# Feed-forward layers of a four-layer hybrid network: tokens grouped by pair of experts, 60 tiles with two experts each

### What does this kernel compute?

```python
x = x + _L0_conv_ref(_gn(x), ...)
x = _L1_conv_ref(x, ...)
t = _to_tokens(x)
t = t + _L2_attn_ref(_ln_t(t), ...)
t = t + _L2_ffn_ref(_ln_t(t), ...)
t = t + _L3_attn_ref(_ln_t(t), ...)
t = t + _L3_ffn_ref(_ln_t(t), ...)
...
def _L2_ffn_ref(x, Wg, bg, W1, b1, W2, b2):      # _L3_ffn_ref is the same
    gate_logits = xf @ Wg + bg                    # 4096 x 8
    top_w, top_i = jax.lax.top_k(gate_logits, 2)
    top_w = jax.nn.softmax(top_w, axis=-1)
    w_dense = jnp.sum(jax.nn.one_hot(top_i, E) * top_w[..., None], axis=1)
    out = jnp.zeros_like(xf)
    for e in range(E):
        h = jax.nn.gelu(xf @ W1[e] + b1[e], approximate=False)
        out = out + w_dense[:, e:e + 1] * (h @ W2[e] + b2[e])
    return out.reshape(B, L, D)
```

### What does the change do?

`phase_ffn` is removed whole (its lines are left out of the diff below) and `phase_moe` comes in its place, for both feed-forward layers. Its first block normalizes all tokens, computes the logits in float32, picks two experts for each token, and counts with triangular and all-ones products how many earlier tokens have the same pair. That gives each token a row in a table `disp` in DRAM, with a region for each of the 28 pairs. Each row holds the normalized token twice, the token, the two gate weights and the token's own number (195 numbers, 780 bytes). GpSimd scatters the rows, 32 indirect DMAs of 128 rows. SyncE writes 128 filler rows behind each pair's tokens. VectorE makes tables that give, for each of 60 tiles, its first row and its two experts. The second block takes the 60 tiles in order: SyncE loads 128 rows and the first weights of the two experts from DRAM, TensorE transposes and multiplies by the two experts, ScalarE applies gelu, VectorE adds bias, weight and residual, GpSimd scatters 128 rows of 64 numbers to their place in DRAM, leaving out the fillers. After the first of the two layers the result is loaded back to `T`. The count of 60 doesn't depend on the data. The first weights are used in float32, not as high and low parts, and aren't loaded or converted at the start.

```diff
+HL_COLS = SECTIONS["l3_v"][1]
+RAW_COLS = SECTIONS["f3_g"][1]
...
+QT = 8
...
+PAIRS2 = E * (E - 1) // 2
+PAY = 3 * C + 3
+G_LO, G_HI, ROW = 3 * C, 3 * C + 1, 3 * C + 2
+CAP = NT * P + P
+FILL = PAIRS2 * CAP
+DISP_ROWS = FILL + P
+LAP = 6
+NTI = 60
+NLAP = NTI // LAP
...
+        phase_moe(nc, Scope(nc), "f2", psum, T, w_raw, weights, prm, ident, mc, disp, t_mid, T)
         phase_small_attention(nc, Scope(nc), sem, "l3", psum, T, shared, W, ident, neg_half, True,
                               prm("bq"), prm("bk"), prm("bv"), None, float(D3) ** -0.5, counts)
-        phase_ffn(nc, sem, "f3", psum, T, shared, W, prm, ident, cst, sel, neg_half, euler, ffn_buffers, out, out_done, counts2)
+        phase_moe(nc, Scope(nc), "f3", psum, T, w_raw, weights, prm, ident, mc, disp,
+                  out.rearrange("p n c -> (p n) c"), None)
...
+def phase_moe(nc, sb, tag, psum, T, w_raw, weights, prm, ident, mc, disp, dest, reload):
 
...
+        @block.sync
+        def _(sp):
+            sp.dma_start(disp[FILL:FILL + P, :], mc["fill"][:, :]).then_inc(s_["filled"], 16)
+            sp.wait_ge(s_["fills"], 1)
+            for a in range(E):
+                for b in range(a + 1, E):
+                    at = sp.value_load(tfill[0:1, a * E + b:a * E + b + 1], min_val=0, max_val=FILL - P)
+                    sp.dma_start(disp[ds(at, P), :], mc["fill"][:, :]).then_inc(s_["filled"], 16)
+
+            sp.wait_ge(s_["filled"], 16 * (PAIRS2 + 1))
+            sp.wait_ge(s_["sent"], 16 * NT)
...
+            def transpose_x(k):
+                pe.wait_ge(s_["xn"], k + 1)
+                need(pe, s_["xtc"], k)
+                for j in range(QT):
+                    last = nc.tensor.transpose(XT8[j // 4][:, j % 4 * P:(j % 4 + 1) * P], dp[:, QT * k + j, 0:2 * C], ident)
...
+            def logits(k):
+                pe.wait_ge(s_["xtc"], k + 1)
+                need(pe, s_["l"], k)
+                for m in range(QT // 2):
+                    for h in range(2):
+                        rows = slice(h * C, (h + 1) * C)
+                        last = nc.tensor.matmul(LG[h][:, m * E:(m + 1) * E], xts[k % 2][rows, (2 * m + h) * P:(2 * m + h + 1) * P],
+                                                w_raw[rows, wg_at:wg_at + E], start=True, stop=True)
...
+            def prefix(k):
+                pe.wait_ge(s_["oh"], k + 1)
+                need(pe, s_["rank"], k)
+                mine = oh[:, quarter(k), :].rearrange("p j g -> p (j g)")
+                nc.tensor.matmul(PF, tri[:, :], mine, start=True, stop=False)
+                for d in range(1, QT):
+                    last = nc.tensor.matmul(PF[:, d * G2:QT * G2], ones[:, :], mine[:, 0:(QT - d) * G2],
+                                            start=False, stop=(d == QT - 1))
+                need(pe, s_["carry"], k + 1)
+                for j in range(QT):
+                    last = nc.tensor.matmul(CNT[:, 0:G2], ones[:, :], oh[:, QT * k + j, :],
+                                            start=(j == 0), stop=(j == QT - 1))
+                last.then_inc(s_["pf"], 1)
...
+            def apply(k):
+                act.wait_ge(s_["nmr"], k + 1)
+                for j in range(QT * k, QT * (k + 1)):
+                    last = nc.scalar.activation(dp[:, j, 0:C], T[:, j, :], ACT.Identity, bias=nmr[:, j:j + 1],
+                                                scale=rstd[:, j:j + 1])
+                last.then_inc(s_["xh"], 1)
+                act.wait_ge(s_["xh"], k + 1)
+                nc.scalar.copy(dp[:, quarter(k), C:2 * C], dp[:, quarter(k), 0:C]).then_inc(s_["xn"], 1)
...
+            def first_max(k, src, mx, r, hot, n):
+
+                q = quarter(k)
+                nc.vector.tensor_reduce(mx[:, q], src[:, q, :], AX, ALU.max).then_inc(s_["top"], 1)
+                dve.wait_ge(s_["top"], n + 1)
+                nc.vector.tensor_tensor(eq[:, q, :], src[:, q, :], per_token(mx[:, q]), ALU.is_equal).then_inc(s_["top"], 1)
+                dve.wait_ge(s_["top"], n + 2)
+                nc.vector.tensor_tensor(eq[:, q, :], eq[:, q, :], rev, ALU.mult).then_inc(s_["top"], 1)
+                dve.wait_ge(s_["top"], n + 3)
+                nc.vector.tensor_reduce(r[:, q], eq[:, q, :], AX, ALU.max).then_inc(s_["top"], 1)
+                dve.wait_ge(s_["top"], n + 4)
+                nc.vector.tensor_tensor(hot[:, q, :], rev, per_token(r[:, q]), ALU.is_equal).then_inc(s_["top"], 1)
+
+            def choose(k):
+                q, n = quarter(k), 11 * k
...
+                dve.wait_ge(s_["l"], k + 1)
+                first_max(k, lg, m1, r1, oh1, n)
+                dve.wait_ge(s_["top"], n + 5)
+                nc.vector.scalar_tensor_tensor(out=lg2[:, q, :], in0=oh1[:, q, :], scalar=-BIG, in1=lg[:, q, :],
+                                               op0=ALU.mult, op1=ALU.add).then_inc(s_["top"], 1)
+                dve.wait_ge(s_["top"], n + 6)
+                first_max(k, lg2, m2, r2, oh2, n + 6)
+                nc.vector.tensor_tensor(dm[:, q], m2[:, q], m1[:, q], ALU.subtract).then_inc(s_["dm"], 1)
...
+            def pair(k):
+
+                q = quarter(k)
+                dve.wait_ge(s_["top"], 11 * (k + 1))
+                nc.vector.tensor_tensor(both[:, q, :], oh1[:, q, :], oh2[:, q, :], ALU.add).then_inc(s_["pair"], 1)
+                nc.vector.tensor_tensor(first[:, q], r1[:, q], r2[:, q], ALU.is_gt).then_inc(s_["gates"], 1)
+                dve.wait_ge(s_["pair"], 2 * k + 1)
+                nc.vector.tensor_tensor(pm[k % 2][:, :, :].rearrange("p j (a b) -> p j a b", a=E),
+                                        both[:, q, :].unsqueeze(3).to_broadcast([P, QT, E, E]),
+                                        both[:, q, :].unsqueeze(2).to_broadcast([P, QT, E, E]), ALU.mult)\
+                    .then_inc(s_["pair"], 1)
+                dve.wait_ge(s_["pair"], 2 * k + 2)
+                nc.vector.tensor_tensor(oh[:, q, :], pm[k % 2][:, :, :],
+                                        mc["upper"][:, :].unsqueeze(1).to_broadcast([P, QT, G2]), ALU.mult)\
+                    .then_inc(s_["oh"], 1)
...
+            def place(k):
+
+                q = quarter(k)
+                dve.wait_ge(s_["pf"], k + 1)
+                dve.wait_ge(s_["carry"], k + 1)
+                pmk = pm[k % 2][:, :, :]
+                nc.vector.tensor_tensor(pmk, PF.rearrange("p (j g) -> p j g", g=G2),
+                                        carry[:, k, :].unsqueeze(1).to_broadcast([P, QT, G2]), ALU.add)\
+                    .then_inc(s_["rank"], 1)
+                nc.vector.tensor_tensor(carry[:, k + 1, :], CNT[:, 0:G2], carry[:, k, :], ALU.add).then_inc(s_["carry"], 1)
+                dve.wait_ge(s_["rank"], k + 1)
+                nc.vector.tensor_tensor(pmk, pmk, oh[:, q, :].bitcast(F32), ALU.mult).then_inc(s_["fr"], 1)
+                dve.wait_ge(s_["fr"], 2 * k + 1)
+                nc.vector.tensor_reduce(slotf[:, q], pmk, AX, ALU.add).then_inc(s_["fr"], 1)
+                dve.wait_ge(s_["fr"], 2 * k + 2)
+                nc.vector.tensor_copy(slot[:, q], slotf[:, q]).then_inc(s_["slot"], 1)
...
+            for k in range(NQ):
+                if k + 1 < NQ:
+                    minus_mean(k + 1)
+                choose(k)
+                pair(k)
+                if k + 2 < NQ:
+                    stats(k + 2)
+                gates(k)
+                place(k)
...
+            nc.vector.tensor_copy(tfill[:, :], carry[0:1, NQ, :]).then_inc(s_["fills"], 1)
...
+            for e, src in enumerate((lo, hi)):
+                nc.vector.tensor_scalar(tsp[:, :, 1 + e], src, float(HID), None, ALU.mult)
+                nc.vector.tensor_scalar(tpe[:, :, e], src, float(HB * C), None, ALU.mult)
+                nc.vector.tensor_scalar(tact[:, :, e], src, float(HB), None, ALU.mult)
+                last = nc.vector.tensor_scalar(tdve[:, :, e], src, float(C), None, ALU.mult)
+            last.then_inc(s_["tabs"], 1)
...
+            for k in range(NQ):
+                pool.wait_ge(s_["slot"], k + 1)
+                pool.wait_ge(s_["gates"], 8 * (k + 1))
+                pool.wait_ge(s_["tcp"], k + 1)
+                pool.wait_ge(s_["xn"], k + 1)
+                for j in range(QT * k, QT * (k + 1)):
+                    if k + 2 < NQ and j == QT * k + 2:
+                        inverse(k + 2)
+                    nc.gpsimd.indirect_dma_start(out=disp, out_offset=bass.IndirectOffsetOnAxis(ap=slot[:, j:j + 1], axis=0),
+                                                 in_=dp[:, j, :], in_offset=None).then_inc(s_["sent"], 16)
+            pool.wait_ge(s_["sent"], 16 * NT)
+
...
+    H = [[bank[2 * p], bank[2 * p + 1]] for p in range(2)]
+    TX = bank[4]
+    YY = [bank[5], bank[6]]
+
+    with nc.Block() as block:
+        @block.sync
+        def _(sp):
+            def step(i, lap, u):
+                need(sp, sc[u], 16 * lap)
+                at = sp.value_load(tsp[0:1, ds(i, 1), 0], min_val=0, max_val=FILL)
```

(200 more changed lines are left out.)

389 lines of the change are left out of this document (176 added, 213 removed).

### Where does the old version spend its time?

One profiled execution on the slowest core, in us unless ns is written; L12 is line 12 of the kernel. 1 busy time (PEld: TensorE's weight loads), 2 busy tenths in 40 slices (PEclk: granted clock), 3 DMA queues, 4 the chain that ended last, 5 costly groups with the idle time before them and its releaser, 6 DMA issues. The chain is left out here.

```text
span 848.5 us, 14412 instructions
## 1 busy us (share of the span) xinstructions
PE 731.6 (86%) x4116; PEld 463.1 (55%) x4116; DVE 523.1 (62%) x1672; ACT 512.7 (60%) x1328; POOL 217.2 (26%) x405
## 2 busy tenths in 40 slices
PE   0629895897799999999589999999599399999997
PEld 0218784896566666666345545553489345544553
DVE  3578995487577777876435555542598445555542
ACT  0515552475588888888256666666377266666664
POOL 0062445100234444343301221200531311111100
PEclk9976867599699999999779999999699699999999
DMA  9600000000000000000000000000000000000000
GB/s 266 126 0 1 0 0 1 1 1 2 1 1 1 0 0 0 0 0 1 2 0 1 2 1 0 0 1 1 0 2 0 1 0 8 7 7 6 7 6 13
DMA packets 2115, 9.85 MB, mean 12 GB/s; under 512 B 276, under 2 KB 1432, under 8 KB 1560
## 3 DMA queue, kind: packets, MB, share of 16 engines
q1 hardware_dynamic: 2072, 9.34, 4.2%
HBM read 8.29 MB, written 1.05 MB: 11 GB/s over the span
## 5 line engine op out<-in xcount | busy, mean ns | idle before, releaser
L1237 ACT ACTIVATE ff_h<-psum,par 128x512 f32<-128x512 f32 x256 | 174.4, 687 | 106.7 <-PE psum L1161 104.9
L1171 PE MATMUL psum<-ff_h,par 128*64 128x512 f32 x512 | 139.6, 624 | 0.1
L962 ACT ACTIVATE l_pr<-psum,l_nm 128x256 f32<-128x256 f32 x256 | 118.2, 481 | 14.5 <-DVE l_nm L993 14.3
L1160 PE MATMUL psum<-xh,w_hl 128*128 128x512 f32 x256 | 115.8, 452 | 0.0
L1161 PE MATMUL psum<-xl,w_hl 128*128 128x512 f32 x256 | 102.8, 402 | 0.0
L990 DVE TENSOR_REDUCE l_sm<-psum 128x4 f32<-128x1024 f32 x64 | 78.4, 1224 | 22.6 <-PE psum L875 21.5
L1331 DVE TENSOR_TENSOR ff_part<-psum,ff_yb 128x512 f32<-128x512 f32 x48 | 33.2, 692 | 93.8 <-ACT ff_yb L1228 93.6
L1160 PEld LDWEIGHTS psum<-xh,w_hl 128*128 128x128 f32 x256 | 49.4, 193 | 71.8 <-ACT ff_h L1237 66.5
L596 POOL TENSOR_TENSOR rstd<-ve,neg_half 128x4 f32<-128x4 f32 (+1 forms) x40 | 35.5, 886 | 207.5 <-DVE ve L591 207.5
L875 PE MATMUL psum<-l_kk,l_qq 64*128 64x256 f32 x512 | 74.8, 413 | 1.9 <-ACT l_pr L962 1.4
L888 PE MATMUL psum<-l_pr,l_wz 128*64 128x256 f32 x512 | 69.3, 392 | 1.3 <-POOL l_wz L1051 1.3
(11 more groups left out here) (204 smaller groups left out, 1481.2 us busy)
## 6 DMA issues: line engine op xcount, KB each, us to landing
w_raw<-weights SPq DMA_DIRECT2D x2, 1508.0 KB, 26.3
xf<-x_feat SPq DMA_DIRECT2D x2, 1024.0 KB, 9.6
par<-small SPq DMA_DIRECT2D x1, 1312.0 KB
T<-x_tok SPq DMA_DIRECT2D x1, 1024.0 KB, 15.7
out<-T SPq DMA_DIRECT2D x8, 128.0 KB, 1.8
con<-consts SPq DMA_DIRECT2D x1, 499.5 KB
w_raw<-weights SPq DMA_DIRECT2D x2, 96.0 KB
vm<-vmem SPq DMA_DIRECT2D x1, 2.0 KB
```

The source lines that it names most:

```text
L962: last = nc.scalar.activation(pr[c][:, u, :], unit(c % 2, u), ACT.Exp, bias=nm[c][:, u:u + 1], scale=SCALE, accum_out=z[c][:, u:u + 1])
L1160: nc.tensor.matmul(HP[i % 2], w, xh[p][:, :], start=True, stop=False)
L1171: nc.tensor.matmul(Y[g % 2][u * C:(u + 1) * C, :], w2[:, b * C:(b + 1) * C], f["h"][(2 * m + u) % 4][:, :], start=(m % HB == 0), stop=(m % ...
L1237: nc.scalar.activation(f["h"][j % 4][:, :], HP[j % 2], ACT.Gelu, bias=b1[:, block_of(j):block_of(j) + 1]).then_inc(s_["gelu"], 1)
```

### How fast was the old version?

| | before |
|---|---|
| median of three runs | 853.78 us |
| profiled execution: time / span of its trace | 850.31 / 848.5 us |
| PE busy | 731.6 us (86%) |
| PE weight loads busy | 463.1 us (55%) |
| DVE busy | 523.1 us (62%) |
| ACT busy | 512.7 us (60%) |
| POOL busy | 217.2 us (26%) |
| instructions | 14412 |
| mean granted clock of TensorE | 0.912 |

### What was predicted before the run?

The prediction took TensorE to bound the changed layers: routing 70, tiles 144, filling, draining and reload 12 make 226 us against 180, 92 more in all, 946 us; less 6 for conversion, 940 us, range 850 to 1045.

### Faster or slower?

New time over old: 1.4135, so slower.

The changed kernel takes 1205.41 us (1200.8 to 1206.13, four runs) against 852.68 us (849.13 to 853.87, four runs): a ratio of 1.4135, 95% interval 1.4077 to 1.4193. The forecast was slower, 940 us, 850 to 1045; it is slower by 353 us, not by 86.

A forecast was written before the change was run, and what follows sets the result against it.

The forecast's parts named there:

- Direction: Both feed-forward layers: 226 us each against 180, so 46 us more per layer, the kernel slower; chance of slower 0.79.
- A tile at 2.4 us set by TensorE: Tile stage: transpose and four products at most 1.4 us, four more products 1.03 us; 60 tiles make 144 us a layer.
- Filling, draining and the reload: Each changed layer, around its tiles: filling and draining the pipeline and the reload cost 12 us.
- The clock, taken as given: Tile stage: TensorE's 1.4 and 1.03 us were read from profile rows, with no term for a changed clock.
- Routing at 70 us: Before the tiles, each layer: four quarters at 12 us make 48 us, statistics, scatters, tables, fills and barrier 22 us.
- No conversion of expert weights at the start, some 6 us: Kernel start: GpSimd's part of converting expert weights, no longer done, may return some 6 us, 946 to 940 us.
- The way to be faster than before, 818 us: Changed layers: products overlap, ScalarE's 1.5 us sets the tile, routing takes 60 us; 162 us a layer; chance of faster 0.17.
- The way to be far slower, 3.3 us a tile, 1045 us: Tile stage: loads, scatters or register loads set a tile of 3.3 us, about 1,045 us in all; no separate chance given.

### Why was the prediction right in its direction and far off in its size?

The main cause of the outcome: the new layer is bound by issue and by latency, and not by arithmetic. A tile costs 3.89 us because SyncE's queue needs that long for three register loads and three DMA issues; with the reload of the first weights left out after six tiles, the kernel took 1139.2 us instead of 1205.4, and then TensorE at half clock sets 3.26 us. In front of the tiles stands a routing stage of 112 us in each layer that hardly any engine is busy in (TensorE 36, VectorE 44, GpSimd 38 us). 112 + 253 us replace 185 us in each layer, and that is the loss: 360 us for both layers, less the 11 us saved at the start of the kernel.

- **Direction, right.** The prediction was that a routing stage and 60 short tiles cost more than eight experts for all tokens, and they do: +182 and +179 us a layer, where it had +46. It read 180 us for a layer before, and the stages take 184 and 186 us; by itself this makes the forecast some 10 us too high.
- **A tile at 2.4 us set by TensorE, the step that failed.** It was read from TensorE's rows at nearly full clock; of SyncE's three loads at addresses from tables the prediction said that no row priced them, and then it let TensorE alone set the sum, so the loads counted for nothing. Measured, the queue that issues them takes 3.79 us a tile and 4.41 at each turn of the loop, 3.89 in the mean: 60 x 3.89 = 233 us instead of 144. With half of TensorE's second product left out the tile stayed as it was (23.4 us for six tiles, 1196.6 us in all), so it is that queue and not TensorE. This one term is 89 us a layer, 179 of the 265 us by which the forecast missed. Filling, draining and the reload took some 20 us (253 - 233) and not 12.
- **The clock, taken as given.** Rows at a granted clock of 0.94 were used for a stage that ran at 0.50. This was the second limit, 3.26 us a tile, hidden under the first: it showed only with the reload of the first weights left out. TensorE was busy for 186 of 190 us there at a granted clock of 0.50. In that kernel three added 128 x 512 float32r products a tile brought the clock to 1.00 and the time from 1139.2 to 1076.1 us. With the same three products added and all of SyncE's loads in place, the clock was 0.85 in one tile stage and 0.53 in most of the other, where TensorE was busy for 188 of 190 us. What holds the clock down is therefore not shown. The Trainium skill, TensorE: Matmul & The Clock Gate, Part 1, has the array throttled by default and released by activity. The stage at 1.00 is in line with that; the two stages at 0.50 and 0.53, with hardly a gap, are not what one would expect from it, and there the measurement decides. At full clock TensorE's own products took about 1.8 us of a tile, from start to start, so the 2.4 us weren't low for TensorE itself. The half clock cost nothing in the tiles as long as the loads set them: at 0.85 a tile still took 3.85 us. What it cost in the routing was not measured.
- **Routing at 70 us, undersized: 113 and 112.** The small VectorE steps were sized nearly right (0.26 us from step to step for 128 x 64 numbers, against 0.22). Too small were the waits between engines: the prediction had 12 us for each quarter of the tokens, and the rows of the quarters were placed at 428.9, 448.6, 468.0 and 479.3 us from a start at 401.3, so 27.6, 19.7, 19.4 and 11.3 us, 78 and not 48. The end behind them took 35 us, where the prediction had 22 with the statistics ahead in it. Two of VectorE's waits in the routing of both layers: what for, us in total, times, longest.

```profile
DVE f_pm L1382 <- PE psum L1249: 35.0, 8, 6.7
...
DVE f_nmr L1307 <- POOL f_rstd L1463: 20.6, 6, 4.5
```

  The first is VectorE waiting for the counting products, at half clock, eight times 4.4 us. The second is a power on GpSimd that in two of the four quarters stands in its queue behind two scatters. How much of either is on the path to the last slots was not separated. The end is the 28 filler writes: they need the final counts, take 31.7 us at 1.13 us each on one queue, and end 23 us after GpSimd is done with the last scatter. Spread over two queues they gave back about 10 us a layer (1185.9 us in all).
- **No conversion of expert weights at the start, some 6 us: 10.9.** All ahead of the first feed-forward layer is 10.9 us shorter. That this is the conversion, and not the smaller load, was not tested.
- **The way to be faster than before, 818 us.** It asked that products overlap, that ScalarE's 1.5 us set the tile and that routing take 60 us (its sum leaves out the 6 us of the conversion that the 940 us count). Even with the reload of the first weights left out and the clock at 1.00 the kernel took 1076 us, at 2.7 us a tile, 0.8 of them for the three added products. To come level with 185 us a layer behind a routing of 112 us, a tile would have to take about (185 - 112) / 60 = 1.2 us, an estimate that leaves nothing for filling and draining; TensorE's own products are above that even at full clock.
- **The way to be far slower, 3.3 us a tile, 1045 us.** It named loads, scatters or register loads as what might set the tile, so the right mechanism was among them; its size was too small, and with it the upper end of the range. Nothing in the kernel before loads a register from a table, so no row had the price.

### What carries over to other kernels?

When a change cuts arithmetic by tiling to small, data-dependent pieces, count for every queue what it issues per piece, register loads and DMA issues too, before the busy time of the big engines; a term that no row prices belongs in the range at its worst, not in the sum at zero. Price short products at both clocks, as here a stage that was full of them kept half clock even without a gap. And work that needs the final counts of a stage, like the filler rows, is latency in front of the next stage, however little it moves: here their writes alone took some 31 us a layer.

### What did the runs show of the hardware?

- One `value_load` on SyncE is a table read of 258 ns and arithmetic of about 152 ns an instruction, and an issue behind it 332 to 478 ns: a write of filler rows with its register load takes 1.13 us of the queue though it moves 97.5 KB. On ScalarE's queue 15 of them took 16.45 us, 1.1 us each.
- An indirect DMA of 128 rows keeps GpSimd 0.96 to 0.98 us, for rows of 780 bytes as for 256; in a row, with 780 bytes, they come every 1.27 us. They land 2.2 to 2.6 us after issue. The Trainium skill, DMA: Bandwidth & Descriptors, Anatomy of one DMA, has a fit of about 2.0 us plus bytes / 436e3 for a DMA issued by GpSimd. For 97.5 KB that makes an estimate of 2.2 us, and the trace shows 2.6.
- With the reload of the first weights left out, TensorE was busy for 195 of 210 us in one tile stage and 186 of 190 us in the other at a granted clock of 0.50, and with wide products between the short ones the clock was 1.00: adding 122 us of products (360 of them, by their rows) made the kernel 63 us faster. In the kernel with all of SyncE's loads the same wide products didn't bring that in one of the two stages: 188 of 190 us busy at 0.53.
